# Wide products as a wave over eight token tiles, with all rows resident in float32

**Profiler page.** How to read it: one execution, slowest core, us unless ns; L and a number is a source line. 1 busy time by engine, 2 the same in 40 slices (tenths; PEclk the granted TensorE clock), 3 DMA queues, 4 the chain that set the end, 5 groups by cost and what they waited for, 6 DMA issues and landing times.

```text
span 2421.5 us, 33871 instructions; the slowest of 8 cores (2383.5 to 2421.5 us)
## 1 busy us (share of the span) xinstructions
PE 2148.2 (89%) x12416; PEld 1230.5 (51%) x12416; DVE 854.8 (35%) x1858; ACT 476.8 (20%) x804; POOL 243.7 (10%) x453
## 2 busy tenths in 40 slices
PE   4999999998988999989987799999954599999983
PEld 3888888854544545444544344444421244444431
DVE  0000000025655666566654423222221233333332
ACT  0000000024544545555543200000010000000011
POOL 1000010011111112111112001010000000000000
PEclk8999999999999999999988999999977799999996
DMA  9999999349999999999979996666699766666678
GB/s 156 165 167 167 169 169 165 64 69 122 147 120 124 144 127 139 136 135 141 134 111 168 181 197 154 145 160 165 158 248 153 188 144 150 146 150 146 150 251 298
DMA packets 456402, 376.69 MB, mean 156 GB/s; under 512 B 348464, under 2 KB 385456, under 8 KB 449456
## 3 DMA queue, kind: packets, MB, share of 16 engines
q0 software_dynamic: 64656, 173.14, 45.8%
q1 hardware_dynamic: 391584, 201.38, 38.8%
HBM read 415.43 MB, written 48.23 MB: 191 GB/s over the span
## 4 chain that ended last, share of the span: by engine, by line
PE 68%; DMA 17%; SPq 6%; issue 4%; DVE 2%; ACT 1%; another core or an unknown queue 0%; POOL 0%; DVEq 0%; ACTq 0%; POOLq 0%
PE P L330 31%; DMA arena<-arena 9%; PE P L288 9%; PE P L291 9%; PE P L306 9%; PE P L366 5%; SPq L728 4%; PE P L385 3%; DMA out<-arena 3%; DMA arena<-xs 2%; DMA arena<-r1sc 1%; SPq L663 1%; DVE arena L552 1%; DMA r1sc<-arena 1%; DMA arena<-r2sc 1%
## 5 line engine op out<-in xcount | busy, mean ns | idle before, releaser
L330 PE MATMUL P<-arena 128*128 128x512 bf16 x4096 | 917.3, 385 | 49.6 <-DVE arena L620 49.6
L330 PEld LDWEIGHTS P<-arena 128*128 128x128 bf16 x4096 | 404.9, 99 | 547.4 <-issue 79.2
L306 PE MATMUL P<-arena 128*128 128x512 bf16 x2048 | 508.2, 383 | 6.8 <-DMA arena<-wq 6.1
L466 ACT ACTIVATE arena<-arena 128x256 bf16<-128x256 f32 (+7 forms) x256 | 320.8, 1253 | 348.7 <-DMA arena<-arena 208.7
L306 PEld LDWEIGHTS P<-arena 128*128 128x128 bf16 x2048 | 202.1, 99 | 214.6 <-issue 14.3
L620 DVE TENSOR_TENSOR arena<-P,arena 128x512 f32<-128x512 f32 x128 | 88.5, 692 | 542.6 <-PE P L341 254.5
L288 PE MATMUL P<-arena 128*128 128x256 bf16 x1984 | 223.2, 274 | 6.4 <-DMA arena<-xs 6.4
L385 PE MATMUL P<-arena 128*128 128x512 bf16 (+1 forms) x640 | 190.6, 363 | 35.3 <-ACT arena L443 30.5
L291 PE MATMUL P<-arena 128*128 128x256 bf16 x1984 | 221.7, 273 | 0.0
L288 PEld LDWEIGHTS P<-arena 128*128 128x128 bf16 x1984 | 195.0, 98 | 29.6 <-issue 6.7
L366 PE MATMUL P<-arena 128*128 128x256 bf16 x1152 | 163.1, 292 | 52.8 <-DMA arena<-arena 52.5
(11 more groups left out here) (44 smaller groups left out, 697.5 us busy)
## 6 DMA issues: line engine op xcount, KB each, us to landing
arena<-xs POOLq DMA_DIRECT2D x31, 2048.0 KB, 49.1
arena<-wq POOLq DMA_DIRECT2D x256, 128.0 KB, 5.0
arena<-wt POOLq DMA_DIRECT2D x64, 512.0 KB, 17.9
arena<-wo POOLq DMA_DIRECT2D x56, 512.0 KB, 17.9
arena<-xo SPq DMA_DIRECT2D x64, 256.0 KB, 9.1
r1sc<-arena SPq DMA_DIRECT2D x64, 256.0 KB, 8.3
arena<-r1sc SPq DMA_DIRECT2D x64, 256.0 KB, 5.8
out<-arena SPq DMA_DIRECT2D x16, 1024.0 KB, 11.7
```

Source lines behind the costliest of these rows:

```text
L306: mm = t.matmul(out, wq[h % 2][:, kc * 128:(kc + 1) * 128], xm[:, 2 * hf:2 * hf + 2, kc, :], start=(kc == 0), stop=(kc == DC - 1))
L330: mm = t.matmul(out, ctx(kc)[:, i * 128:(i + 1) * 128], wb[b % 2][:, kc * FW:(kc + 1) * FW], start=(kc == 0), stop=last)
L466: sc.activation(dst[:, 0:n], src[:, 0:n], AF.Exp, bias=mx[:, col:col + 1], scale=-1.0, accum_out=ls[:, col:col + 1]).then_inc(S["a_exp"], 1)
```

**Starting point.**

| what | value |
|---|---|
| time, median of three runs | 2427.0 us (lowest 2419.92) |
| the profiled execution's own time, and its span on the slowest core | 2423.0 us, 2421.5 us |
| TensorE busy over the span | 2148.2 us (89%) |
| VectorE, ScalarE, GpSimd busy | 854.8, 476.8, 243.7 us |
| HBM read, written | 415.43 MB, 48.23 MB |
| one task of 32 wide products in the chain of waits (2297.11 us) | 6.91 us |
| 1960 to 2100 us: TensorE busy, granted clock, DMA share | 140.00 us, 1.00, 0.69 |
| 1840 to 1900 us: the same | 4.43 us, 0.57, 1.19 |
| 2340 to 2422 us: the same, and the rate of the transfers | 29.46 us, 0.67, 0.79, 286 GB/s |

**Task.**

```python
q, kv = x @ Wq, x @ Wkv
weights = softmax(causal(q @ k.T) / sqrt(128))
x = layernorm(x + (weights @ v) @ Wo + bo)
h = einsum('bsd,nrd->nbsr', x, lora_A)
lora_out = einsum('nbsr,nor->bso', h, lora_B * (2.0 * lora_weights)[:, None, None])
x = layernorm(x + x @ W.T + bias + lora_out)
```

**Modification.** All eight 128x4096 rows stay in SBUF in float32 from the load of x to the store of the output; the scratch tensors in HBM are gone. The wide products of a block run over all eight PSUM banks at once, one chunk of the contraction per step, with tile `j` one step behind tile `j-1`, and two steps behind in the last block of a layer and the first of the second. Weights come through a ring of ten 2 KB slots (20 KB per partition), each for two chunks, and the first eight units go to a free row ahead of time. Normalised rows are turned by 32 TensorE transposes per tile through PSUM, copied back by VectorE and ScalarE (two copies of 128x1024 each per tile). The LoRA matrix passes through the ring, too. The scratch of DMA descriptors is halved.

```diff
-SCRATCH = 4096
+SCRATCH = 2048
...
+OFF_ROW = (73728, 90112, 106496, 122880, 139264, 155648, 172032, 188416)
+OFF_RING = (65536, 67584, 69632, 71680, 204800, 206848, 208896, 210944, 212992, 215040)
+NR = 10
+NE = 8
...
+TILES = (7, 0, 6, 1, 5, 2, 4, 3)
...
+def begin(gb, j):
+    if gb < 7:
+        return 33 * gb + j
+    if gb == 7:
+        return 33 * gb + 2 * j
+    if gb == 8:
+        return 2 * j
+    return 41 + 34 * (gb - 9) + (j if gb < 15 else 2 * j)
...
+        bank = [P[i][:, 512 * u:512 * u + 512] for i in (2, 0, 1, 3) for u in range(2)]
...
+            g.wait_ge(S["t_q"], 62)
+            for u in range(NE):
+                g.wait_ge(S["t_s"], 6 * 58 + u)
+                for k in range(2):
+                    g.dma_start(out=early[u][:, 512 * k:512 * k + 512],
+                                in_=d_wo[0][:, 2 * u + k, :]).then_inc(S["we%d" % u], 16)
+            g.wait_ge(S["t_pv"], 128)
+            for u in range(NE, UNITS):
+                if u >= NE + NR:
+                    unit_free(g, u - NR)
+                dst = ring[(u - NE) % NR]
+                if u < LAT0:
+                    src = d_wo[u // 16][:, 2 * (u % 16):2 * (u % 16) + 2, :]
+                elif u < WT0:
+                    src = d_lat[:, 8 * (u - LAT0):8 * (u - LAT0) + 8, :]
                 else:
+                    b, c = (u - WT0) // 16, (u - WT0) % 16
+                    src = d_wt[b][:, 2 * c:2 * c + 2, :]
+                    if c == 12:
+                        if b >= 1:
+                            g.wait_ge(S["t_g"], 8 * (NB + b))
+                        g.dma_start(out=lbt, in_=d_lbt[:, b * FW:(b + 1) * FW]).then_inc(S["lbt"], 16)
+                g.dma_start(out=dst.rearrange("p (k w) -> p k w", k=src.shape[1]),
+                            in_=src).then_inc(S["wr%d" % ((u - NE) % NR)], 16)
+        def unit_free(g, u):
+            if u >= WT0:
+                g.wait_ge(S["t_w"], 15 * NB + u - WT0 + 1)
+            elif u >= LAT0:
+                g.wait_ge(S["t_h"], 2)
+            elif u % 16 == 15:
+                g.wait_ge(S["t_g"], 8 * (u // 16) + 8)
+            else:
+                g.wait_ge(S["t_w"], 15 * (u // 16) + u % 16 + 1)
...
+            def wide(gb, j, kc):
+                i = TILES[j]
+                if kc == 0:
...
+                if kc < DC:
+                    if j == 0 and kc % 2 == 0:
+                        unit_here(unit_of(gb, kc))
+                    w = unit_at(unit_of(gb, kc))[:, (kc % 2) * FW:(kc % 2) * FW + FW]
+                    last = gb < NB and kc == DC - 1
+                    mm = t.matmul(bank[j], ctx[:, kc, i * 128:(i + 1) * 128], w, start=(kc == 0), stop=last)
                     if last:
                         mm.then_inc(S["t_g"], 1)
+                    elif j == 7 and kc % 2 == 1:
+                        mm.then_inc(S["t_w"], 1)
+                else:
+                    if j == 0:
+                        t.wait_ge(S["lbt"], 16 * (gb - NB + 1))
+                        t.wait_ge(S["a_h"], 2)
+                    t.matmul(bank[j], hb[:, i * 128:(i + 1) * 128], lbt,
+                             start=False, stop=True).then_inc(S["t_g"], 1)
+            def wave(first, last, step):
+                for j in range(8):
+                    for gb in range(first, last):
+                        kc = step - begin(gb, j)
+                        if 0 <= kc < (DC if gb < NB else DC + 1) and not (gb == 0 and j < 6 and kc < 2 * NE):
+                            wide(gb, j, kc)
+            def turned_rows(j):
+                i = TILES[j]
+                for gr in range(4):
+                    out = bank[VIA[j][gr % 2]].bitcast(BF16)
+                    if gr == 0:
+                        t.wait_ge(S["v_y"], j + 1)
+                    if gr == 2:
+                        t.wait_ge(S["a_y"], j + 1)
...
+                    for k in range(8):
+                        mm = t.transpose(out[:, k * 128:(k + 1) * 128], ctx[:, 8 * gr + k, i * 128:(i + 1) * 128],
+                                         mask[:, 256:384])
+                    mm.then_inc(S["t_t"], 1)
...
+                        for kc in range(8 * (d - 60) + c, 8 * (d - 60) + (c + 1 if c < 5 else 8)):
+                            wide(0, 0, kc)
+                            wide(0, 1, kc)
                     if d >= 2 and c < 2:
                         pv(d - 2, c == 1)
             pv(62, False)
             pv(62, True)
+            for kc in range(2 * NE):
+                for j in range(2, 6):
+                    wide(0, j, kc)
             pv(63, False)
             pv(63, True)
+            for step in range(begin(NB - 1, 7) + DC):
+                wave(0, NB, step)
+            for j in range(4):
+                turned_rows(j)
+            lora(0)
+            for j in range(4, 8):
+                turned_rows(j)
+                wave(NB, 2 * NB, 2 * (j - 4))
+                wave(NB, 2 * NB, 2 * (j - 4) + 1)
+            lora(1)
+            for step in range(8, begin(2 * NB - 1, 7) + DC + 1):
+                wave(NB, 2 * NB, step)
...
+            def second_half(j):
+                deviation(j)
+                i = TILES[j]
+                sc.activation(ctx[:, 16:32, i * 128:(i + 1) * 128], row[j][:, 2048:4096].rearrange("p (k c) -> p k c", k=16),
+                              AF.Identity, bias=nmr[:, j:j + 1], scale=rstd[:, j:j + 1]).then_inc(S["a_y"], 1)
...
+            def prepared(gb, j):
+                x = row[j][:, (gb % NB) * FW:(gb % NB + 1) * FW]
+                if gb < NB:
+                    v.wait_ge(S["xr%d" % j], 16 * (gb + 1))
+                else:
+                    if gb == NB:
+                        v.wait_ge(S["v_y"], j + 1)
+                        v.wait_ge(S["a_y"], j + 1)
+                    v.tensor_scalar(x, x, mv[:, j, 0:1], rstd[:, j:j + 1],
+                                    ALU.subtract, ALU.mult).then_inc(S["v_n"], 1)
+                    v.wait_ge(S["v_n"], 8 * (gb - NB) + j + 1)
+                if j == 0:
+                    v.wait_ge(S["bbc"], 16 * (gb + 1))
+                v.tensor_tensor(x, x, bbc, ALU.add).then_inc(S["v_x"], 1)
+            def block_out(gb, j):
+                x = row[j][:, (gb % NB) * FW:(gb % NB + 1) * FW]
+                v.wait_ge(S["v_x"], 8 * gb + j + 1)
+                v.wait_ge(S["t_g"], 8 * gb + j + 1)
+                v.tensor_tensor(x, bank[j], x, ALU.add).then_inc(S["v_r"], 1)
+                v.wait_ge(S["v_r"], 8 * gb + j + 1)
+                v.bn_stats(bn[:, j, gb % NB, :], x).then_inc(S["v_bn"], 1)
+            def rows_out(ln, j):
+                m = QTS * ln + j
+                i = TILES[j]
+                block_out(NB * ln + NB - 1, j)
+                v.wait_ge(S["v_bn"], 64 * ln + 56 + j + 1)
+                v.bn_aggr(mv[:, j, :], bn[:, j, :, :]).then_inc(S["v_mv"], 1)
+                v.wait_ge(S["a_sd"], m + 1)
+                v.reciprocal(rstd[:, j:j + 1], sd[:, j:j + 1]).then_inc(S["v_rs"], 1)
+                v.wait_ge(S["v_rs"], m + 1)
+                v.scalar_tensor_tensor(nmr[:, j:j + 1], mv[:, j, 0:1], -1.0, rstd[:, j:j + 1],
+                                       ALU.mult, ALU.mult).then_inc(S["v_nm"], 1)
+                x = row[j][:, 0:2048]
+                if ln == 0:
+                    v.tensor_scalar(ctx[:, 0:16, i * 128:(i + 1) * 128], x.rearrange("p (k c) -> p k c", k=16),
+                                    mv[:, j, 0:1], rstd[:, j:j + 1], ALU.subtract, ALU.mult).then_inc(S["v_y"], 1)
+                else:
+                    v.tensor_scalar(x, x, mv[:, j, 0:1], rstd[:, j:j + 1],
+                                    ALU.subtract, ALU.mult).then_inc(S["v_y"], 1)
+            def even_groups(j):
+                i = TILES[j]
+                for gr in (0, 2):
+                    v.wait_ge(S["t_t"], 4 * j + gr + 1)
+                    v.tensor_copy(ctx[:, 8 * gr:8 * gr + 8, i * 128:(i + 1) * 128],
+                                  bank[VIA[j][0]].bitcast(BF16).rearrange("p (k c) -> p k c", k=8)).then_inc(S["v_t"], 1)
...
+            def residual(gb, j):
+                if gb >= 1:
+                    sy.wait_ge(S["v_x"], 8 * (gb - 1) + j + 1)
+                elif j == 1:
+                    sy.wait_ge(S["t_w"], NE)
+                sy.dma_start(out=row[j][:, gb * FW:(gb + 1) * FW], in_=d_xo[TILES[j], gb]).then_inc(S["xr%d" % j], 16)
...
+            sy.wait_ge(S["t_pv"], 128)
+            bias(0)
+            for j in (0, 2, 3, 4, 5, 6, 7, 1):
+                residual(0, j)
+            for gb in range(1, NB):
+                for j in range(8):
+                    residual(gb, j)
+                bias(gb)
+            for gb in range(NB, 2 * NB):
+                bias(gb)
+            for j in range(8):
+                sy.wait_ge(S["v_y"], 8 + j + 1)
+                sy.dma_start(out=d_out[TILES[j]][:, 0:2048], in_=row[j][:, 0:2048]).then_inc(S["out"], 16)
+                sy.wait_ge(S["a_y"], 8 + j + 1)
```

(259 more changed lines are left out.)

96 lines of the change are left out of this document (11 added, 85 removed).

**Effect.** The kernel now needs 3.2% less time.

The kernel after takes 2346.8 us (median of four runs; 2424.4 before, also over four), 0.968 of the time of before (95% interval 0.965 to 0.971), 78 us less. The profiled execution took 2345.1 us, with a span of 2343.5 us.

What follows compares the result with a forecast made beforehand. TensorE was taken to set the time, losing it between the layers and at the end. Gains of 60 and 15 us less 12 us net 63, a few more for unforeseen waits: 2365 us, range 2325 to 2425.

Steps and rivals of the forecast that it cites:

- Between the layers: Stretch between the two layers: about 98 us lost by TensorE before, 38 us after, so a gain of 60 us.
- The step that named the cause: Between the layers: about 98 us lost to spill, row reload and DMA turn of the rows, one row after another.
- The row's price: Normalisation between the layers: about 4.2 us per row on VectorE plus 2.2 us for two copies out of PSUM.
- the forecast's sum by VectorE's rows: Eight rows between layers: 51 us, begun 12 us before products end, 14 us LoRA inside; with cold clock 38 us lost.
- The end: After the last products: stores start about 8 us before the last product and take 45 to 58 us; gain 15 us.
- The seam at the start: Where wide products begin: 32 fewer products fill the last heads (7 us), ring starts empty (5 us); loss 12 us.
- The 5 us for an empty ring: Start of the wide products: the weight ring starts empty only after the last context product, costing 5 us.
- The way to slower: Weight ring: pieces taking 22 us against 19 us lose 3 us on each of 27 turns; 2445 us; slower 0.13.

**Why the prediction was right, and where it was not.**

The forecast was 2365 us, faster; measured were 2346.8 us. It put 98 us of loss between the layers before and 38 after, 15 us gained at the end, 12 us lost where the wide products begin.

**Main cause.** The gain is 61 us between the layers and 24 us at the end, less 7 us; each is a loss of TensorE's time beyond the wide products at their steady 0.216 us. Between the layers the slowest core of the kernel before lost 104 us, the median of the eight cores 87. The largest part that was shown is a collision: DMA turns and reloads of single rows ran beside loads of whole weight blocks, 4 MB issued at once, and one turn was held for 49.17 us. Holding back just one of these blocks in the kernel before, with everything else left as it was, cut that loss to 62.4 us (median 59.5). The change ends the collision on both sides: weights come in 256 KB units at the pace of the products (DMA share 0.01 to 0.31 between the layers), and the rows no longer use the DMA engines there. At the end the kernel before lost 60 us, 48 of them to the reload of rows into two buffers; without the reloads that loss was 12.6 us.

**Between the layers: size right, cause incomplete, with some luck.** Forecast was a gain of 60 us, measured 60.7. Both losses were put 5 to 6 us too low (98 for 104.3, 38 for 43.6), so the difference came out. The 98 us were read from the core with the largest loss of the eight; the median core gained 43 us there. The step that named the cause, "the spill, the row reload and the DMA turn of the rows, one row after another", left out the weight loads, 42 us on the slowest cores and 27 by the medians in the run with one block held back. It also put one price on parts that do not add up: turning the rows with TensorE alone in the kernel before took the loss to 45.2 us, leaving the reloads out alone took it to 62.5, and the whole change reaches 43.6. Going back to DMA turns in the kernel after costs 4.1 us (6.9 by the medians). So in the kernel after the TensorE turn is worth little; resident rows and the paced ring together (they were not tried apart) do the work, while in the kernel before the turn alone would have done it.

**The row's price.** Forecast 4.2 us a row on VectorE and 2.2 us for two copies from PSUM; the stores of two successive rows at the end start 4.05 us apart (2297.94 and 2301.99 us), and two copies took 2 x 0.69 us on VectorE. Of the loss of 43.6 us that is left, the 256 transposes fill 20.8 us of TensorE, which the forecast's sum by VectorE's rows did not name, and TensorE's waits are about 19 us (10.7 us of them for VectorE's copies). The LoRA products cost 3 us more than at the steady price: the first 64 took 9.68 us and the second 64 took 7.15. The granted clock was 0.79 over 1820 to 1840 us, so partly at the lower of its two levels (1.2 GHz) after TensorE had waited for rows, and 1.00 (2.4 GHz) over 1840 to 1860.

**The end: right mechanism, wrong size.** Forecast was a gain of 15 us, measured 23.9. The stores began at 2297.94 us, 9 us before the last product, and 16.8 MB took 45.6 us, 368 GB/s: the fast edge of the 45 to 58 us put down. The Trainium skill (DMA: Bandwidth & Descriptors, Where 436 GB/s comes from) gives about 358 GB/s as HBM's limit for one core. The trace agrees as long as all cores store: 349 to 360 GB/s on each of the eight over 2300 to 2320 us. Core 6, the slowest, moved 410 GB/s over 2320 to 2340 us, and the span of core 7 had ended at 2325.2 us. What is left at the end is these stores: the products of the eight rows end within 14 us, a normalised row of 2.1 MB is finished every 4.05 us (518 GB/s), and the transfers do not keep up. The kernel before without reloads, whose rows finish 7.1 us apart, lost only 12.6 us there; that the wave's bunching makes the difference is read from the two traces and was not tried by itself.

**The seam at the start: half as dear.** Forecast were 12 us lost. The 32 products that no longer fill the last heads cost 6.9 us, as forecast (7). The 5 us for an empty ring did not add: TensorE waited 3.22 us for the first unit, and before it waited 3.94 us there for another reason.

**The way to slower did not come.** It put 2445 us on a ring whose pieces take 22 us each, over 27 turns of the ring (252 units in ten slots make 25). The 256 KB pieces landed in 3.9 to 4.5 us (medians; the longest in 22.4), against 19 us of room, and all wide products together waited 4.0 us. The old 17.9 us was the time of a piece of twice the size in a burst of eight; how long such a piece takes alone was not tried.

The Trainium skill (DMA: Bandwidth & Descriptors, Issuing engines are not separate DMA queues) says that transfers issued by different engines share the same 16 DMA engines and interleave. These traces agree, and show the size: on the slowest core GpSimd's burst stretched SyncE's turn to 49.17 us, and with the burst held back the same turn took 9.11.

**What to carry to other kernels.**

When a buffer swap lets a whole block of weights go out at once, look at what else is in flight at that moment: pace the block by its consumer, or hold it until the small transfers on the critical path have landed; here one wait in the old kernel cut the median core's loss between the layers from 86.7 to 59.5 us and the time to 0.981 of before. A second wait, which held the block ahead of it back by some 17 us, only put the collision elsewhere. Two parts of a change that each remove one side of a collision do not add up, so test each alone and undo each alone before saying which was worth the effort. A wave that ends all tiles together hides little of their stores (9 of 45.6 us here); another order for the last block was not tried.

**What was not expected of the hardware.**

A DMA transpose holds the issuing queue for most of the time until it lands: a 128x3584 bfloat16 turn held SyncE's queue for 4.25 us with no other transfer of rows beside it (landed after 6.2), 7 to 9 us beside reloads and spills, and 49.17 us beside eight weight pieces with a cast (landed after 57.9). A plain 1 MB store held it for 0.33 us. Moving a 4 MB load by some 17 us did not shrink its cost; it hit the next transfer in line (19.73 and 13.49 us).
